# Down projection of the first mixture: a 128-row matmul per tile, and the last 64 rows of two neighbouring tiles in the two halves of the array

**Trace summary.** How to read it: one execution, slowest core, us unless ns; L and a number is a source line. 1 busy time by engine, 2 the same in 40 slices (tenths; PEclk the granted TensorE clock), 3 DMA queues, 4 the chain that set the end, 5 groups by cost and what they waited for, 6 DMA issues and landing times.

```text
span 1201.5 us, 16100 instructions
## 1 busy us (share of the span) xinstructions
PE 1059.5 (88%) x3776; PEld 594.4 (49%) x3777; DVE 534.7 (45%) x1351; ACT 291.3 (24%) x638; POOL 383.0 (32%) x305
## 2 busy tenths in 40 slices
PE   6799999873187999999999999949989998989995
PEld 3355555431043555555555555536633444656663
DVE  5733444589962333333333333357751230344443
ACT  3122332132042222222222222224433211222221
POOL 2600000030001455555555555400060114355563
PEclk9799999996555999999999999979999999999998
DMA  9011000040001777788787777662232123477663
GB/s 287 6 52 52 35 35 35 18 158 1 9 0 40 169 178 182 189 188 212 166 208 183 189 165 190 142 238 105 88 115 96 38 105 137 90 165 159 133 142 54
DMA packets 60986, 142.74 MB, mean 119 GB/s; under 512 B 14871, under 2 KB 14999, under 8 KB 60448
## 3 DMA queue, kind: packets, MB, share of 16 engines
q0 software_dynamic: 25984, 51.56, 23.3%
q1 hardware_dynamic: 34976, 90.88, 22.0%
HBM read 105.63 MB, written 47.51 MB: 127 GB/s over the span
## 4 chain that ended last, share of the span: by engine, by line
PE 77%; DVE 12%; DMA 5%; issue 3%; ACT 2%; DVEq 1%; SPq 0%; POOLq 0%; POOL 0%; ACTq 0%
PE bank L1003 21%; PE bank L974 15%; PE bank L823 5%; PE bank L851 5%; PE bank L1106 5%; PE bank L1096 5%; PE bank L807 4%; PE bank L788 4%; PE bank L956 3%; PE bank L1067 2%; PE bank L1049 2%; PE bank L796 2%; PE bank L980 2%; DVE XL L1154 2%; DMA X<-x 1%
## 5 line engine op out<-in xcount | busy, mean ns | idle before, releaser
L1003 PE MATMUL bank<-wbuf,XE 128*128 x640 | 222.1, 491 | 1.2 <-ACT XE L679 1.0
L974 PE MATMUL bank<-wbuf,hT 96*128 x320 | 150.7, 593 | 0.7 <-issue 0.7
L1003 PEld LDWEIGHTS bank<-wbuf,XE 128*128 128x128 f32 x640 | 116.4, 192 | 66.3 <-issue 3.6
L1402 DVE COPY hT<-bank 96x256 f32<-96x256 f32 (+1 forms) x116 | 48.9, 422 | 122.8 <-PE bank L980 122.8
L701 ACT ACTIVATE sg<-bank 128x192 f32<-128x192 f32 x80 | 26.4, 330 | 306.6 <-PE bank L1003 306.6
L1457 DVE TENSOR_TENSOR hm<-bank,sg 128x192 f32<-128x192 f32 x80 | 28.7, 358 | 151.2 <-ACT sg L701 151.2
L515 POOL DMA_INDIRECT x_d<-Y,si x40 | 63.5, 1588 | 95.8 <-DVE Y L1460 52.4
L515 POOL DMA_INDIRECT x_d<-XL,si x40 | 63.5, 1587 | 78.0 <-DMA x_d<-Y,si 29.1
L679 ACT ACTIVATE XE<-bank 128x512 f32<-128x512 f32 x116 | 68.7, 592 | 23.5 <-PE bank L851 15.1
L974 PEld LDWEIGHTS bank<-wbuf,hT 96*128 96x128 f32 x320 | 54.5, 190 | 39.7 <-issue 39.4
L1003 PE MATMUL bank<-cbuf,XE 128*128 x288 | 70.7, 390 | 2.4 <-ACT XE L679 2.4
(11 more groups left out here) (234 smaller groups left out, 1565.2 us busy)
## 6 DMA issues: line engine op xcount, KB each, us to landing
wbuf<-w_up SPq DMA_DIRECT2D x32, 768.0 KB, 4.5
wbuf<-w_down SPq DMA_DIRECT2D x32, 384.0 KB, 5.5
cbuf<-w SPq DMA_DIRECT2D x16, 512.0 KB, 5.1
qkv<-ctx SPq DMA_DIRECT2D x8, 512.0 KB, 3.5
x_d<-X SPq DMA_DIRECT2D x8, 512.0 KB, 2.8
rows_d<-XL SPq DMA_DIRECT2D x4, 1024.0 KB, 6.0
cbuf<-ctx_t SPq DMA_DIRECT2D x8, 512.0 KB, 4.3
cbuf<-ctx SPq DMA_DIRECT2D x8, 512.0 KB, 3.4
```

The lines of the kernel that those rows point to most:

```text
L974: mm = pe.matmul(bank[3 + b][:], hT[0:size, k, :], wd(k), start=(k == 0), stop=(k == 1))
L1003: mm = pe.matmul(bank[1][:, 0:width], XE[:, c, :], place(wu, e, c), start=(c == 0), stop=(c == KC - 1))
```

**Old kernel.**

| | before |
| --- | --- |
| median of 3 runs | 1205.31 us |
| the profiled execution, its time and its span | 1203.17 us, 1201.5 us |
| TensorE busy, share of the span | 1059.5 us, 88% |
| up projection of the first mixture, L1003, matmul records | 640, 222.1 us |
| down projection of the first mixture, L974, matmul records | 320, 150.7 us |
| weight loads of the down projection, L974 | 320, 54.5 us |
| hidden values copied by VectorE, both mixtures, L1402 | 116, 48.9 us |
| DMA of the down weights, L328 | 32 of 384 KB, 5.5 us to landing |

**Computes.**

```python
def expert_step(y, params):
    wgu, wd, cw = params                 # (384, 512), (512, 192), (2048,)
    gu = x @ wgu.T
    g, u = jnp.split(gu, 2, axis=-1)     # 192 hidden values each
    h = jax.nn.silu(g) * u
    y = y + h @ wd.T * cw[:, None]       # the down projection
    return (y, None)
y, _ = jax.lax.scan(expert_step, y0, (gate_up_proj, down_proj, combine.T))
```

**Modification.** The 192 hidden values of a tile are cut into 128 and 64 instead of 96 and 96. The 128 are one full matmul in each tile. The 64 of an even tile and the 64 of the next one are two matmuls of 64 rows, placed in the upper and the lower half of the array, into the banks of their two tiles; they follow the odd tile's full matmul. So that the odd tile's 64 values land on partitions 64 to 127, its second transpose takes columns 64 to 191 of hm. The down weights come in four DMAs, with the last 64 rows on both halves of the partitions, and ScalarE copies the odd tile's lower half to a buffer of its own, wtail. hT holds two tiles, and four banks take the results instead of two. VectorE weighs two tiles together behind each even tile's hidden values, and GpSimd takes gathers and adds in pairs. One more VectorE operation bounds two entries of the list that says which adds wait; semaphores of the later input are shared with those of the first.

```diff
             def load_down0(e, b):
-                sp.dma_start(wdn[0:FH, b:b + 1, :, :], w_down[bass.ds(e, 1), :, :, :].rearrange("e p k l -> p e k l")).then_inc(
-                    (M0["down_load_a"], M0["down_load_b"])[b], 16)
+                rows = w_down[bass.ds(e, 1), :, :, :].rearrange("e p k l -> p e k l")
+                over = P - FH
+                for dst, src in ((wdn[0:FH, b:b + 1, 0, :], rows[:, :, 0, :]),
+                                 (wdn[FH:P, b:b + 1, 0, :], rows[0:over, :, 1, :]),
+                                 (wdn[0:FT, b:b + 1, 1, :], rows[over:FH, :, 1, :]),
+                                 (wdn[FT:P, b:b + 1, 1, :], rows[over:FH, :, 1, :])):
+                    sp.dma_start(dst, src).then_inc((M0["down_load_a"], M0["down_load_b"])[b], 16)
...
+                if pairs:
+                    for b in range(4):
+                        take(b, b + 1)
+                    add(0, 1, None, None)
+                    add(1, 2, None, 16)
+                    with pool.Fori(1, quads - 1) as i:
+                        for b in (0, 2):
+                            for k in range(2):
+                                take(b + k, at(i, 4, b + k + 1))
+                            for k in range(2):
+                                add((b - 2) % 4 + k, at(i, 4, b + k - 1), at(i, 32, 8 * b - 16), earlier_experts(i * 4 + b + k - 2))
...
+            def copy_tail(g, n):
+
+                e = act.value_load(tab[0][0:1, bass.ds(g, 1)], min_val=0, max_val=E0 - 1)
+                act.wait_ge(M0["down_weights"], e + 1)
+                if not isinstance(n, int):
+                    act.wait_ge(M0["down_mm"], n * 2 - 1)
+                act.activation(wtail[FT:P, :].rearrange("p (a l) -> p a l", a=1), wdn[FT:P, bass.ds(e % 2, 1), 1, :],
+                               ACT.Copy).then_inc(M0["tail_ok"], 1)
...
                 with act.Fori(1, quads - 1) as i:
                     for b in range(4):
                         hidden(at(i, 4, b))
                         take_rows(M, m, at(i, 4, b + 1), b, i * 4 + b + 4)
+                        if m == 0 and b % 2 == 0:
+                            copy_tail(i * 4 + (b - 1), at(i, 2, b // 2))
...
+            def down_first(b, n, e, wd):
+
+                pe.wait_ge(M0["down_weights"], e + 1)
+                pe.wait_ge(M0["ht_ready"], n)
+                if not isinstance(n, int):
+                    pe.wait_ge(M0["y_ready"], n - 2)
+                pe.matmul(bank[3 + b][:], hT[:, 2 * (b % 2), :], wd, start=True, stop=False)
+
+            def down_rest(b, wds):
+
+                for k, (rows, wd) in enumerate(zip((slice(0, FT), slice(FT, P)), wds)):
+                    pe.matmul(bank[3 + b + k][:], hT[rows, 2 * k + 1, :], wd, start=False, stop=True,
+                              tile_position=(k * FT, 0)).then_inc(M0["down_mm"], 1)
+
+            def hidden_transposes0(n, odd):
+                pe.wait_ge(M0["hm_ready"], n)
+                for k, lo in enumerate((0, FT if odd else P)):
+                    mm = pe.transpose(bank[2][:, k * P:(k + 1) * P], hm[:, lo:lo + P], ident[:])
+                mm.then_inc(M0["ht_mm"], 1)
...
+                def tile(b, g, n, e, half=None):
 
                     tr(b, n)
+                    if m == 0:
+                        first((b - 2) % 4, g - 2, e[b - 2])
+                        if b % 2:
+                            rest((b - 3) % 4, half, e[b - 3])
+                        e[b] = expert_of(g)
+                        hidden_transposes0(g, not b % 2)
+                        up(g, e[b])
+                        return
...
+                    if m == 0:
+                        hidden_out0(g + 1, b)
+                        if b % 2 == 0 and not first:
+                            for k in range(2):
+                                y(g + (k - 2), (b - 2 + k) % 4, e.get(b + k - 2), free)
+                        return
...
             def weighted0(g, b, ed):
-                dve.tensor_scalar(Y[b][:], bank[3 + b % 2][:], cw[:, b:b + 1], None, ALU.mult).then_inc(M0["y_ready"], 1)
+                dve.tensor_scalar(Y[b][:], bank[3 + b][:], cw[:, b:b + 1], None, ALU.mult).then_inc(M0["y_ready"], 1)
```

More of the change, by code:

```diff
@@ L26 @@
 FH = F0 // 2
+FT = F0 - P
 THRESHOLD = 0.5
@@ L171, in flamingo_kernel @@
         wup = wbuf[:, 0:2 * KC * 2 * F0].rearrange("p (b c f) -> p b c f", b=2, c=KC)
+        wtail = sb("wtail", [P, L])
         wdn = wbuf[:, 2 * KC * 2 * F0:].rearrange("p (b k l) -> p b k l", b=2, k=2)
@@ L267, in flamingo_kernel @@
         ct_in = [sem(f"ct_in{b}") for b in range(2)]
-        x3_in = [sem(f"x3_in{q}") for q in range(len(PARTS))]
         (normed2_ok, xnT4_mm, xnT4_ok, scores4_mm, masked4_ok, max4_ok, exp4_ok, attnT4_mm, attnT4_ok, rsum4_ok, readout4_mm, dve4) = (
@@ L280, in flamingo_kernel @@
         sparse += "up_load_a up_load_b down_load_a down_load_b up_weights down_weights "
-        M0 = expert_sems("0", sparse + "act_ready")
+        M0 = expert_sems("0", sparse + "act_ready tail_ok")
         M1 = expert_sems("1", sparse + "pre_ok")
@@ L347, in _, with load_weights, arrived @@
             sp.dma_start(rows0_v[:, :, L:ROW], comb[:]).then_inc(comb_stored, 16)
-            def load_weights(M, m, n_experts, load_up, load_down, loaded=False):
-                def arrived(b, count):
-                    sp.wait_ge((M["up_load_a"], M["up_load_b"])[b], count)
+            def load_weights(M, m, n_experts, load_up, load_down, down_parts=1, loaded=False):
+                def arrived(b, n):
+                    sp.wait_ge((M["up_load_a"], M["up_load_b"])[b], n * 16)
                     sp.sem_inc(M["up_weights"], 1)
-                    sp.wait_ge((M["down_load_a"], M["down_load_b"])[b], count)
+                    sp.wait_ge((M["down_load_a"], M["down_load_b"])[b], n * (16 * down_parts))
                     sp.sem_inc(M["down_weights"], 1)
@@ L362, in load_weights @@
                 for b in range(2):
-                    arrived(b, 16)
+                    arrived(b, 1)
                 with sp.Fori(0, n_experts // 2 - 1) as i:
@@ L370, in load_weights @@
                         load_down(i * 2 + 2 + b, b)
-                        arrived(b, at(i, 16, 32))
+                        arrived(b, i + 2)
             sp.wait_ge(table_ok[0], 1)
-            load_weights(M0, 0, E0, load_up0, load_down0, loaded=True)
+            load_weights(M0, 0, E0, load_up0, load_down0, 4, loaded=True)
             def load_ct(n, b):
@@ L389, in _ @@
             for q, (lo, hi) in enumerate(PARTS):
-                sp.dma_start(X[:, lo:hi, :], x2_v[:, lo:hi, :]).then_inc(x3_in[q], 16)
+                sp.dma_start(X[:, lo:hi, :], x2_v[:, lo:hi, :]).then_inc(x_in[q], 16)
             sp.dma_start(sw1_sb, sw1).then_inc(shared_in, 16)
@@ L488, in _, with experts @@
             pool.tensor_scalar(mmul, mmul, float(L) ** -0.5, None, ALU.mult).then_inc(mask_ok, 1)
-            def experts(M, m, width, rows, dest, gmax, before_adds=None):
+            def experts(M, m, width, rows, dest, gmax, before_adds=None, pairs=False):
                 pool.wait_ge(lists_ok, m + 1)
@@ L527, in experts @@
                 quads = quads_of(pool, m, gmax)
+                if pairs:
[9 more added lines that the diff above has]
+                                add((b - 2) % 4 + k, at(i, 4, b + k - 1), at(i, 32, 8 * b - 16), earlier_experts(i * 4 + b + k - 2))
+                    for b in range(6):
+                        add((b + 2) % 4, quads * 4 + (b - 5), quads * 32 + (b // 2 * 16 - 48), earlier_experts(quads * 4 + (b - 6)))
+                    return
                 take(0, 1)
@@ L546, in _ @@
             pool.wait_ge(x_stored, 16 * NB)
-            experts(M0, 0, ROW, rows0_d, x2_d, G0)
+            experts(M0, 0, ROW, rows0_d, x2_d, G0, pairs=True)
             pool.wait_ge(sb2_ok, 1)
@@ L689, in expert_rows @@
                     take_rows(M, m, b + 1, b, b + 4)
+                    if m == 0 and b == 2:
+                        copy_tail(1, 1)
                 with act.Fori(1, quads - 1) as i:
@@ L696, in expert_rows @@
                     take_rows(M, m, at(quads, 4, b - 3), b)
+                    if m == 0 and b % 2 == 0:
+                        copy_tail(quads * 4 + (b - 5), at(quads, 2, b // 2 - 2))
                 hidden(at(quads, 4, 0))
+                if m == 0:
+                    copy_tail(quads * 4 - 1, at(quads, 2, 0))
             def silu(g1):
@@ L1004, in up, with first, rest @@
                     mm.then_inc(M["up_mm"], 1)
-                def tile(b, g, n, e):
-                    tr(b, n)
+                def first(b, g, e):
+                    down_first(b, g + 1, e, wd[:, bass.ds((e % 2), 1), 0, :])
+                def rest(b, n, e):
+                    pe.wait_ge(M0["tail_ok"], n)
+                    down_rest(b, [wd[0:FT, bass.ds((e % 2), 1), 1, :], wtail[FT:P, :]])
+                def tile(b, g, n, e, half=None):
+                    tr(b, n)
+                    if m == 0:
```

(39 more changed lines are left out.)

**Effect.** The edit cost 0.78% of the run time.

| | before | after |
| --- | --- | --- |
| median | 1205.31 us | 1214.18 us (5 runs, 1213.22 to 1219.89) |
| ratio, 95% interval | | 1.0078 (1.0061 to 1.0094) |
| the profiled execution, its time and its span | 1203.17, 1201.5 us | 1213.22, 1211.5 us |
| from the first tile's row transposes to the last tile's (80 tiles) | 377.99 to 771.13: 393.14 us | 376.56 to 777.95: 401.39 us |

A forecast was written before the change was run, and what follows sets the result against it. The prediction took TensorE alone to set the pace in the first mixture. From 1205 us it took 17 for hidden tail records, added 8 for layout changes and 1 for the last adds: about 1197 us, range 1176 to 1214.

The forecast's parts named there:

- stays off the path: First mixture: XE is ready 0.60 us after 608.14, before it is needed; adds can lag because Y has four buffers.
- about 1 us for the last adds: End of the first mixture: the last two adds come as a pair, about 1 us later.
- only one in four of the records: Down projection, 40 pairs of tiles: of four tail records only one, 0.43 us, is hidden beside another, saving 17 us.
- 8 us off for the changes of layout: TensorE, two layout changes a pair: each exposes part of a weight load, say 0.1 us, giving back 8 us.
- The rival of the prediction: Down projection: halves run one after the other, each layout change costs 0.2 us, 16 us in all, 1221 us; slower 0.26.

**Why the prediction was wrong.**

The forecast was 1197 us, a gain; the kernel became 0.8% slower, 1214.18 us against 1205.31.

- Main cause. The change made TensorE wait for weights. SyncE announces an expert's up weights only after it has issued the next down load. The pairing frees the down weights one tile later wherever an expert ends on an even tile, and the load became four transfers, about 2.15 us of issue instead of 0.33. TensorE waited 8 times for an announcement, 17.4 us in all, where it had waited for none, and the half clock (the 1.2 GHz level) behind the waits lengthened the up projection by 9.9 us. These 27 us ate a gain of 20. About 20 of them lie at five places where the weights had already landed and only the announcement was missing; about 7 lie at three places where the load itself landed late. Shown in the kernel before, with its matmuls untouched: the late release alone made it 0.4% slower, the four transfers alone changed nothing (0.9999), and both together made it 1.8% slower, with five waits, 12.7 us, in the same five tiles.
- The step that failed is that everything else the change adds "stays off the path", with no time taken for it beyond about 1 us for the last adds. The prediction looked at XE (the transposed tokens, the input of the up projection) and at the adds, and passed over the down load, which it never followed to what SyncE does next. That TensorE was 100% busy said that the announcement had come in time so far, not by how much. The slack could have been read: in the eighth tile before, the issue of the down load ended 4.5 us ahead of the up projection that needed the announcement behind it, which is less than a tile of 4.96 us.
- The matmuls were worth more than forecast. The prediction let only one in four of the records of the 64-row matmuls (the tail) be hidden, 17 us, and took 8 us off for the changes of layout. All tail records ran side by side, two and two, starting 0.01 us apart, which would hide 0.86 us a pair and leave 0.86. The tail took 1.06 us instead of 0.86 and the hidden transposes after it 0.37 instead of 0.22, so the two changes of layout cost 0.35 us a pair and 0.50 us stayed. With no weights to wait for, the 80 tiles took 372.61 us against 393.14: 20.5 us.
- The Trainium skill, "TensorE: Matmul & The Clock Gate", Part 3, says that matmuls in different row groups overlap and start about 4 ns apart; the 0.01 us here agrees. That a change of tiling mode drains the engine, as the Trainium skill, "TensorEngine Tiling (Array Packing)", Key Properties, says without a price, agrees with the 0.35 us.
- The rival of the prediction, halves that run one after the other (1221 us), lay nearer to the time, but for a cause that did not occur.
- The rest of the added work did stay off the path: VectorE's two results at once, ScalarE's copy of the tail weights and the paired adds leave no wait of TensorE's among the tiles of the profiled execution. The end of the mixture came 2.0 us later, where about 1 us had been taken for it. With one transfer for the down weights TensorE waited once for a gather, 3.23 us; gathers made it wait 0.34 to 1.23 us in runs with the matmuls of before too, so the pairs are not shown to be the cause.
- That the matmul part is a gain once the announcement is sooner was seen twice. With one transfer of the same bytes the kernel took 1199.17 us, ratio 0.9939 to the kernel before; with TensorE waiting on the up load's own semaphores 1203.92 us, ratio 0.9978. The second fell short of what had been expected by 8 us. About 4 us were lost in even tiles, which took 4.19 to 4.23 us instead of 4.10, and 4.5 us in one tile where TensorE still waited, 2.55 us, for the load itself. The reckoning does not close: the tiles of the profiled execution took 17.8 us less than in the kernel after, where the ratios show 12.
- The three late loads are explained in part. SyncE asks for the next up weights only when the down load before has landed, so a late release delays the load as well as the announcement: the three had 5.43 to 6.75 us from issue to need, where they had had 8.26 to 9.01. Why they then took 7 to 9 us to land (median 5.3) is open; it was not tried by itself.

**What to carry to other kernels.**

When a change delays the moment that frees a buffer, follow the queue that waits for it: every announcement and load that stands behind that wait in program order is delayed too, even those for data that has long landed. Two small costs on such a queue may each cost little or nothing (here 4 us and none) and together far more (20 us), so try them together. Let the consumer wait on the load's own semaphore, or keep the refill to one transfer, before the matmuls are made faster. The first removes the wait for the announcement, not a load that is itself issued late.

**What the runs showed of the hardware.**

- Two float32 matmuls of 64 rows in the two halves of the array, into two banks, ran fully side by side: records at 608.11 and 608.12, then 608.64 and 608.65, four records in 1.06 us where four full ones took 1.72.
- Going into the halves and back cost 0.20 and 0.15 us: the first weight load of the new layout is not seen ahead of the matmul before it (the load at 608.11 begins with its own matmul), and the next transposes took 0.37 us instead of 0.22.
- A wait of 2.3 us amid steady work brought the 1.2 GHz level: granted clock 0.58 over the 3.6 us behind it, and 4.33 us instead of 2.75 for the up projection. Over all the runs, eleven of twelve waits of 2.30 to 3.44 us were followed by an up projection of 4.23 to 4.54 us, and one, of 2.54 us, by 2.84. Behind waits of 0.3 to 1.8 us it took 2.84 us.
- Four transfers took SyncE about 2.15 us to issue (2.13 to 2.20 for most experts, 3.0 to 3.1 for three), one of 384 KB 0.33 us, and one of 512 KB 0.33 us.
